# Last tile's scores first in self-attention's drain, and cross-attention's queries and keys projected by batch in two row tiles

### What is the reference?

```python
def reference(x, ctx_2048, ...):
    x = x + _L0_attn_ref(_layernorm(x, axis=-1), ...)
    x = x + _L0_xattn_ref(_layernorm(x, axis=-1), ctx_2048, ..., 64)
    x = x + _L0_ffn_ref(_layernorm(x, axis=-1), ...)
    return x

def _L0_attn_ref(x, ...):                      # 16 heads of 16 features, within a sequence of 64
    q = (x @ q_w.T + q_b)...                   # then rope on q and k
    attn = jnp.einsum('bhqd,bhkd->bhqk', q, k) * scaling
    probs = jax.nn.softmax(attn, axis=-1)
    ...
    return out @ out_w.T + out_b

def _L0_xattn_ref(mask, encodings, ...):       # mask is x: sequence = batch n, 64 rows e, 256 columns t
    x = jnp.transpose(mask, (0, 2, 1))
    qkv = x @ w_in.T + b_in                    # 8 heads of 8 features
    scores = jnp.einsum('bqhd,bkhd->bhqk', q, k) / jnp.sqrt(d)
    band = jnp.abs(idx[:, None] - idx[None, :]) <= local_size
    attn = jax.nn.softmax(jnp.where(band[None, None], scores, neg), axis=-1)
    o = jnp.einsum('bhqk,bkhd->bqhd', attn, v).reshape(n, t, e)
    y = jax.nn.relu(jnp.transpose(o @ w_out.T + b_out, (0, 2, 1))) * encodings
    return jnp.einsum('nit,io->not', y, w_ct) + b_ct[None, :, None]
```

### What does the change do?

In self-attention, step 18 (`TILES + 2`) begins with the scores of the last tile. In step 19 the output product of tile 14, the copy of its turned heads and its residual sum come behind the weighted values of tile 15. The pairs from 7 on use the banks `ps_a` and `ps_b`, and the pairs 8 to 11 move to steps 18 and 19, two in each.

In cross-attention the weights of queries and of keys, which were 128 x 128 with the rows of both batches, are put together by batch: one product for each batch, with K = 64, in the upper or the lower half of the array's rows, so that the output's partitions are queries and keys and the columns are tokens. The tiles projected ahead go on with all 128 rows, one half of which are zeros, into one bank; the eleven of the second block go into `ps_a` and the second half of `ps_c`, the bank of the turned heads. The projection now stands ahead of the transposes of `on`. The parts, the rests and the scratch follow the new order: one partition's write is 1 KB long instead of 512 B, and a stack load reads, for each of its 48 rows, four pieces of 512 B in place of one of 2 KB.

```diff
@@ -219,7 +219,33 @@
+        def products(i, t, s):
+            pe.wait_ge(attT_copied, i + 1)
+            if live(t, 2):
+                pe.wait_ge(v_copied, t - 1)
+            else:
+                want(pe, x1_done, i)
+            for ch in range(2):
+                m = pe.matmul(ps_v[:, 0:D], attT[:, ch, :], c["wo"][:, ch, :], start=(ch == 0), stop=(ch == 1))
+            m.then_inc(y_done, 1)
+        def scores(i, t, s):
+            ahead("tensor", pe, t, "scores free")
+            pe.wait_ge(masked, i + 1)
+            want(pe, sub_done, i)
+            for ch in range(2):
+                for g, b in ((0, 0), (1, 0), (0, 1), (1, 1)):
+                    r = slice(64 * g, 64 * g + 64)
+                    m = pe.matmul(ps_s[64 * b:64 * b + 64, g, D * ch:D * (ch + 1)].rearrange("p (h k) -> p h k", k=SEQ),
+                                  qkT[r, s, ch, 64 * b:64 * b + 64], kTm[r, s, ch, :, 64 * b:64 * b + 64],
+                                  start=True, stop=True)
+            m.then_inc(s_done, 1)
         def body(t, turn, s0):
+            if t == TILES + 2:
+                scores(t - 3, t, (s0 - 3) % SLOTS)
             if live(t, 4):
@@ -255,33 +281,13 @@
                 m.then_inc(qkT_done, 1)
-            if live(t, 3):
-
-                i, s = t - 3, (s0 - 3) % SLOTS
-                ahead("tensor", pe, t, "scores free")
-                pe.wait_ge(masked, i + 1)
-                want(pe, sub_done, i)
-                for ch in range(2):
-                    for g, b in ((0, 0), (1, 0), (0, 1), (1, 1)):
-                        r = slice(64 * g, 64 * g + 64)
-                        m = pe.matmul(ps_s[64 * b:64 * b + 64, g, D * ch:D * (ch + 1)].rearrange("p (h k) -> p h k", k=SEQ),
-                                      qkT[r, s, ch, 64 * b:64 * b + 64], kTm[r, s, ch, :, 64 * b:64 * b + 64],
-                                      start=True, stop=True)
-                m.then_inc(s_done, 1)
+            if live(t, 3) and t < TILES + 2:
+                scores(t - 3, t, (s0 - 3) % SLOTS)
             if t <= TILES:
             ahead("tensor", pe, t, "project")
-            if live(t, 5):
-
-                i, s = t - 5, (s0 - 5) % SLOTS
-                pe.wait_ge(attT_copied, i + 1)
-                if live(t, 2):
-                    pe.wait_ge(v_copied, t - 1)
-                else:
-                    want(pe, x1_done, i)
-                for ch in range(2):
-                    m = pe.matmul(ps_v[:, 0:D], attT[:, ch, :], c["wo"][:, ch, :], start=(ch == 0), stop=(ch == 1))
-                m.then_inc(y_done, 1)
+            if live(t, 5) and t != TILES + 3:
+                products(t - 5, t, (s0 - 5) % SLOTS)
             if live(t, 1):
@@ -293,7 +299,10 @@
             if t in SCORED:
-                pe.wait_ge(sub_done, min(t - 2, TILES))
+                if SCORED[t] < OTHER_BANKS:
+                    pe.wait_ge(sub_done, min(t - 2, TILES))
+                else:
+                    pe.wait_ge(qkT_copied, TILES)
                 ahead("tensor", pe, t, "scores")
@@ -308,6 +317,8 @@
                 m.then_inc(o_done, 1)
+            if t == TILES + 3:
+                products(t - 5, t, (s0 - 5) % SLOTS)
             if live(t, 1):
...
@@ -371,6 +382,11 @@
                     nc.scalar.copy(probT[:, 4 * half:4 * half + 4, :].rearrange("p h t -> p (h t)"), ps_pT[:, half, :]).then_inc(pT_copied, 1)
+            if t == TILES + 3:
+                i, s = t - 5, (s0 - 5) % SLOTS
+                act.wait_ge(attT_done, i + 1)
+                want(act, y_done, i)
+                nc.scalar.copy(attT[:, :, :].rearrange("p c t -> p (c t)"), ps_o[:, 0:2 * P]).then_inc(attT_copied, 1)
             ahead("scalar", act, t, "norm")
...
@@ -462,8 +483,9 @@
 MEASURED = 13
-SCORED = {10: 0, 11: 1, 12: 2, 13: 3, 14: 4, 15: 5, 16: 6, 17: 7, 18: 9, 19: 11}
-SCORED_LATE = {17: 8, 18: 10}
+SCORED = {10: 0, 11: 1, 12: 2, 13: 3, 14: 4, 15: 5, 16: 6, 17: 7, 18: 8, 19: 10}
+SCORED_LATE = {18: 9, 19: 11}
+OTHER_BANKS = 7
 EARLY_SCORES = 2
@@ -524,7 +546,7 @@
     out_bias = sb("b_out_bias", [P, 1])
-    split = sb("split", [P, SLOTS, 2, 3, D], BF16)
+    split = sb("split", [P, SLOTS, 3, 2, D], BF16)
     minus_one = sb("minus_one", [PARTS, 64], BF16)
@@ -534,7 +556,7 @@
-    scratch = nc.dram_tensor("qk_terms", [SLOTS, 2, TERMS, D2, 2, 8, D], BF16, kind="Internal").ap()
+    scratch = nc.dram_tensor("qk_terms", [SLOTS, 2, TERMS, D2, 2, 4, 2, D], BF16, kind="Internal").ap()
     topT = sb("topT", [P, SLOTS, D], BF16)
@@ -620,6 +642,12 @@
+    def pair_banks(j):
+        return ps_s if j < OTHER_BANKS else [ps_a, ps_b]
+    def halves(ps):
+        return [ps[:, n * D:(n + 1) * D] for n in range(2)]
     LAGS = 8
@@ -633,8 +661,8 @@
             step = at[1] - at[0] if len(at) > 1 else 1
-            dst = scratch[s, qk, at[0]:at[-1] + 1:step].rearrange("m d g x t -> (d g x) m t")
-            part = split[:, s, qk, j, :].rearrange("p (o t) -> p o t", o=1).broadcast_to([P, len(at), D])
+            dst = scratch[s, qk, at[0]:at[-1] + 1:step].rearrange("m d g y n t -> (d g y) m (n t)")
+            part = split[64 * qk:64 * qk + 64, s, j, :, :].rearrange("p (o n) t -> p o (n t)", o=1).broadcast_to([64, len(at), 2 * D])
             sp.dma_start(dst, part).then_inc(written[s], 16)
@@ -665,7 +693,7 @@
                     sp.dma_start(stack[qk][64 * g:64 * g + ROWS, s, 4 * n:4 * n + 4, :],
-                                 scratch[s, qk, :, :, g, 4 * n:4 * n + 4, :].rearrange("m d x t -> (m d) x t")).then_inc(stacked[n][s], 16)
+                                 scratch[s, qk, :, :, g, :, n, :].rearrange("m d y t -> (m d) y t")).then_inc(stacked[n][s], 16)
...
@@ -838,12 +866,12 @@
-        def project(i, ps):
+        def project(i, by_batch, rows):
...
             want(pe, rest_done, 2 * i)
-            for qk in range(2):
-                m = pe.matmul(ps[:, qk * D:(qk + 1) * D], c["w_qk"][:, qk, :], z[:, i % Z_SLOTS, :], start=True, stop=True)
+            for n in range(2):
+                m = pe.matmul(by_batch[n], c["w_qk"][rows[n], n, :], z[rows[n], i % Z_SLOTS, :], start=True, stop=True)
             m.then_inc(qk_done, 1)
@@ -873,12 +901,14 @@
                 pe.wait_ge(stacked[n][s], 64 * (i // SLOTS + 1))
+            if j == OTHER_BANKS:
+                pe.wait_ge(topT_copied, 1)
             want(pe, max_done, BOTH * i + u)
             for k in range(2):
-                mask(ps_s[k], b + k)
+                mask(pair_banks(j)[k], b + k)
             for k in range(len(bank_units(b))):
                 for odd in range(2):
-                    m = score(n, b + odd, k, s, ps_s[odd], stack[0], stack[1], ROWS)
+                    m = score(n, b + odd, k, s, pair_banks(j)[odd], stack[0], stack[1], ROWS)
                     if k == len(bank_units(b)) - 1:
...
@@ -905,7 +935,7 @@
             if what == "scores free":
-                pairs = [j for at in (SCORED, SCORED_LATE) for before, j in at.items() if before < t]
+                pairs = [j for at in (SCORED, SCORED_LATE) for before, j in at.items() if before < t and j < OTHER_BANKS]
                 if pairs:
@@ -936,6 +966,7 @@
                 pe.wait_ge(oT_copied, 2 * (i + 1))
+                want(pe, rest_done, 2 * min(t, TILES))
                 want(pe, onT_copied, i)
@@ -946,16 +977,18 @@
                 values(t - 3)
+            if u == 9 and live(t, 0):
+                want(pe, topT_copied, t - 3)
+                want(pe, zT3_copied, t - 7)
+                want(pe, on_done, t - 5)
+                want(pe, onT_copied, t - 6)
+                project(t, two_banks, [slice(0, 64), slice(64, P)])
             if u == 9 and live(t, 6):
...
                 m.then_inc(onT_done, 1)
-            if u == 9 and live(t, 0):
-                want(pe, topT_copied, t - 3)
-                want(pe, zT3_copied, t - 7)
-                project(t, ps_a)
             if u == 11 and live(t, 8):
@@ -1017,18 +1050,18 @@
-        def first_part(i, s, ps):
+        def first_part(i, s, by_batch):
...
             want(act, written[s], WRITES * 16 * (i // SLOTS))
-            for qk in range(2):
-                nc.scalar.activation(split[:, s, qk, 0, :], ps[:, qk * D:(qk + 1) * D], ACT.Identity,
-                                     bias=c["b_qk"][:, qk:qk + 1]).then_inc(part0_done, 1)
+            for n in range(2):
+                nc.scalar.activation(split[:, s, 0, n, :], by_batch[n], ACT.Identity,
+                                     bias=c["b_qk"][:, n:n + 1]).then_inc(part0_done, 1)
...
             act.wait_ge(rest_done, 2 * (i + 1))
-            nc.scalar.copy(split[:, s, :, 1, :], rest[:, s, :, :]).then_inc(part1_done, 1)
+            nc.scalar.copy(split[:, s, 1, :, :], rest[:, s, :, :]).then_inc(part1_done, 1)
...
@@ -1266,6 +1299,7 @@
         ps_c = late_bank("b_ps_c")
+        two_banks = [ps_a[:, 0:D], ps_c[:, D:2 * D]]
         ps_o = late_bank("b_ps_o")
@@ -1727,12 +1761,12 @@
-        out = of_heads(w).reshape(D2, 2, 2, 4, 64)
```

(43 more changed lines are left out.)

### What does the profiler show before the change?

The page is one execution under the profiler, slowest core; times in us unless marked ns, Lnnn a source line. Parts: engine busy times, 40 slices in busy tenths (PEclk is TensorE's granted clock), DMA queues, the critical chain, the costliest instruction groups (busy, mean ns, idle before and its releaser), DMA issues.

```text
span 435.0 us, 15190 instructions
## 1 busy us (share of the span) xinstructions
PE 401.6 (92%) x6188; PEld 270.0 (62%) x6188; DVE 293.5 (67%) x616; ACT 247.0 (57%) x575; POOL 196.7 (45%) x323
## 2 busy tenths in 40 slices
PE   6689998999999887889999999999999999999997
PEld 3346665676666564666777667767666554554575
DVE  1667888788987784767777777777656324249572
ACT  2336676666645433777777787768657564434400
POOL 7646776667664602325455665545313322133200
PEclk9969999999999999999999999999989999999999
DMA  5800025521310000444555455545432000000022
GB/s 180 289 12 15 28 60 164 174 89 36 101 38 2 9 5 2 129 122 145 157 156 156 143 154 158 163 124 157 141 104 64 9 28 2 2 0 0 2 96 97
DMA packets 45915, 38.20 MB, mean 88 GB/s; under 512 B 5270, under 2 KB 38934, under 8 KB 45846
## 3 DMA queue, kind: packets, MB, share of 16 engines
q1 hardware_dynamic: 45846, 37.23, 28.1%
HBM read 21.41 MB, written 15.73 MB: 85 GB/s over the span
## 4 chain that ended last, share of the span: by engine, by line
PE 41%; SPq 6%; ACT 5%; DMA 3%; DVE 3%; issue 2%; POOL 1%; DVEq 0%; POOLq 0%; ACTq 0%
PE b_ps_o L836 8%; PE b_ps_s L1379 4%; SPq L667 4%; PE b_ps_s L1387 4%; PE b_ps_s L815 3%; DMA stack<-top_rows 3%; PE b_ps_t L815 2%; PE b_ps_s L1539 2%; ACT b_prob L1082 2%; PE b_ps_s L823 2%; PE b_ps_t L823 2%; PE b_ps_b L929 2%; SPq L638 1%; PE b_ps_o L966 1%; PE b_ps_c L1539 1%
## 5 line engine op out<-in xcount | busy, mean ns | idle before, releaser
L1136 DVE TENSOR_REDUCE b_top<-b_ps_s 128x2 f32<-128x384 f32 (+1 forms) x192 | 108.8, 592 | 46.2 <-PE b_ps_s L823 44.5
L1082 ACT ACTIVATE b_prob<-b_ps_t 128x384 f32<-128x384 f32 (+1 forms) x192 | 98.6, 532 | 54.4 <-PE b_ps_t L823 54.0
L823 PE MATMUL b_ps_s<-stack 48*64 48x128 bf16 (+1 forms) x1024 | 62.3, 230 | 0.0
L823 PE MATMUL b_ps_t<-stack 51*64 51x128 bf16 (+1 forms) x1024 | 60.6, 229 | 0.0
L823 PEld LDWEIGHTS b_ps_t<-stack 51*64 51x64 bf16 x1024 | 47.8, 107 | 0.0
L823 PEld LDWEIGHTS b_ps_s<-stack 48*64 48x64 bf16 x1024 | 46.1, 107 | 0.1
L836 PE MATMUL b_ps_o<-b_prob,b_v_bd 128*32 128x192 f32 (+1 forms) x1024 | 42.5, 308 | 0.0
L815 PE MATMUL b_ps_s<-band_in,identb 64*64 64x256 bf16 x256 | 34.9, 286 | 6.3 <-DVE prob L408 3.0
L815 PE MATMUL b_ps_t<-band_in,identb 64*64 64x256 bf16 x256 | 34.4, 288 | 3.7 <-DMA stack<-top_rows 2.9
L803 POOL TENSOR_TENSOR g_vare<-g_mv,consts 128x1 f32<-128x1 f32 x16 | 3.4, 212 | 75.0 <-DVE g_mv L1205 75.0
L293 PE MATMUL b_ps_a<-consts,zT 128*128 128x512 f32 x64 | 33.8, 655 | 1.3 <-ACT qkT L362 0.8
(11 more groups left out here) (194 smaller groups left out, 947.8 us busy)
## 6 DMA issues: line engine op xcount, KB each, us to landing
stack<-qk_terms SPq DMA_DIRECT2D x128, 96.0 KB, 2.3
qk_terms<-split SPq DMA_DIRECT2D x32, 192.0 KB, 2.5
qk_terms<-split SPq DMA_DIRECT2D x32, 128.0 KB, 2.1
consts<-in_consts SPq DMA_DIRECT2D x4, 630.5 KB, 4.9
xres<-in_x SPq DMA_DIRECT2D x16, 128.0 KB, 2.2
qk_terms<-split SPq DMA_DIRECT2D x32, 64.0 KB, 1.8
enc<-in_ctx SPq DMA_DIRECT2D x16, 128.0 KB, 2.2
out<-b_prob SPq DMA_DIRECT2D x8, 256.0 KB, 2.1
```

The costliest lines, as they stand in the source:

```text
L823: m = pe.matmul(ps[64 * x:64 * x + 64, col:col + w], left[r, s, at, 64 * kb:64 * kb + 64], right[r, s, at, tok:tok + w], start=False, stop ...
L1082: nc.scalar.activation(prob[:, n, START[b]:START[b] + COLS[b]], ps_t[u % 2][:, 0:COLS[b]], ACT.Exp, scale=float(D2) ** -0.5).then_inc(exp_ ...
L1136: nc.vector.tensor_reduce(dst, src, AX.X, ALU.max).then_inc(max_done, 1)
```

### What were the times without the change?

| | before |
|---|---|
| time, median of 3 runs | 438.62 us (434.6 to 443.34) |
| profiled execution | 436.79 us, span 435.0 us |
| granted TensorE clock, mean | 0.984 |
| PE busy | 401.6 us (92%) |
| DVE busy | 293.5 us (67%) |
| ACT busy | 247.0 us (57%) |
| POOL busy | 196.7 us (45%) |
| chain that ended last, by engine | PE 41%, SPq 6%, ACT 5%, DMA 3%, DVE 3% |
| DMA packets | 45915, 38.20 MB; under 512 B 5270, under 2 KB 38934, under 8 KB 45846 |

### What happened to the run time?

The edit cost 1.2% of the run time.

| | before | after |
|---|---|---|
| median of 20 runs of each | 434.52 us | 440.23 us |
| ratio | | 1.0116, 95% interval 1.0088 to 1.0145 |
| profiled execution, span | 435.0 us | 439.1 us |
| granted TensorE clock, mean | 0.984 | 0.977 |
| chain that ended last | PE 41%, SPq 6%, ACT 5%, DMA 3% | PE 36%, SPq 9%, DMA 8%, ACT 3% |

The account below looks back on a forecast made before the run. The prediction took TensorE to set most of the step in the steady part, with self-attention's drain as the other stretch that matters. It summed 438.6 - 4 - 2.5, layout at 0, to about 432 us, between 425 and 439.

Parts of the forecast that it names:

- a shorter drain of self-attention: Self-attention after its last full step: last scores start about 3.4 us earlier; 4 us off, between 2.5 and 5.5.
- a shorter projection of queries and keys: Steady part: two products overlap, about 0.45 us instead of 0.86, in roughly half of eleven steps; 2.5 us off.
- the new layout of the transfers: Scratch writes in half as many pieces, stack loads in four of 512 bytes, same bytes: 0, give or take 3 us.
- the prediction's strongest way to a slower kernel: Stack loads' smaller pieces hold up queue; tops land 1.5 us later in eleven steps, +16.5 us, about 449; slower 0.09.

### Why was the prediction wrong?

The prediction was 432 us, 6.5 us below a median of 438.62 us from three runs; 20 runs of each kernel gave 440.23 us after the change and 434.52 before, ratio 1.0116. It added up three terms: 4 us for a shorter drain of self-attention, 2.5 us for a shorter projection of queries and keys, and nothing, give or take 3 us, for the new layout of the transfers. The first two had the right sign on their own stretch; the third decided the outcome. With the whole change but all transfers as they were before, the kernel took 428.27 us (ratio 0.9855), so the transfers cost 2.6%, about 11 us.

**The main cause.** The new layout writes the parts of queries and keys to the scratch in DRAM from 64 partitions each instead of 128. With this alone added to the shortened drain, the kernel went from 428.28 to 436.01 us (ratios to the kernel before 0.9787 and 1.0016, so 2.3% or 10 us by the ratios, 7.7 us by the medians); an issue of such a write on the queue of SP rose from 0.432 to 0.607 us, its time to landing from 2.2 to 2.7 us. There are six such writes in each step, 6 x 0.175 = 1.05 us of queue time. Over ten full turns the queue was issuing for 10.10 of 12.19 us before the whole change and for 11.89 of 13.11 us after it, and TensorE's waits for the loads of queries, keys and maxima grew from 8.9 to 29.2 us. The write of the maxima's rows, which nothing in the change touches, landed in 2.4 us instead of 1.7, and with the writes from 64 partitions alone also in 2.4. The step that failed is this one: the prediction reckoned the write layout by bytes and pieces ("half as many pieces, of twice the length"), put it at nothing, and did not ask what half the partitions would do. The length of the runs did not matter: from 64 partitions in runs of 512 B it was 436.54 us. Whether the longer issue or the later landing costs more, no run separates.

The Trainium skill's page "SBUF — State Buffer", section "Door 1: The DMA port swizzle", says that DMA bandwidth goes by how many of SBUF's ports the partitions reach, and that partitions 0 to 63, or 64 to 127, reach half of them. The later landing agrees in its direction (192 KB in 2.9 us after the change, 2.5 before); the port itself is seen in no run here.

**The loads in pieces** were the prediction's strongest way to a slower kernel, and they are the second cause, not the first. Four pieces of 512 B for each row, in place of one run of 2 KB, raised a load's landing from 2.3 to 2.7 us; added to the shortened drain alone they took the kernel from 428.28 to 430.48 us, within the intervals of each other. The prediction had the maxima's rows land 1.5 us later behind them; with the pieces alone it was 0.2 us (1.9 instead of 1.7). In the full change, taking the pieces out brought 1.0116 down to 0.9920, about 8 us. So the same delay cost about 2 us or about 8. In the first case the queue was issuing for 86% of its turns, in the second for 91%; that its slack decides is the likely reading, and no run shows it by itself.

Side by side, as ratios to the kernel before, all with the shortened drain: 0.9787 with the old transfers, 0.9837 with the pieces alone, 1.0016 with the new writes alone (0.9920 when the new projection is there too, on another chip), 1.0116 with both and the new projection. The writes cost 1.3 to 2.3% beside whole loads and 2.8% beside loads in pieces, the pieces 0.5% beside the old writes and 1.0 to 2.0% beside the new ones. The order of the two causes holds; their sizes are not known better than this.

**The drain** was forecast at 4 us and became 4.8 us shorter. The last tile's scores started 0.15 us behind the subtraction that they need, and not 3.60: these 3.45 us are the mechanism that was forecast (3.4 us), and that step was right. The other 1.3 us were not forecast. In the trace of the kernel before, TensorE's granted clock was 0.66 from 161 to 166 us of the drain, and 1.00 in the whole drain after the change; the transposes of the last tile's probabilities took 1.84 us before (first row) and 1.10 after (second row):

```profile
161.70 1.84 PE L231 MATMUL ps_pT<-consts,prob 128*128 128x128 f32 x8
157.32 1.10 PE L257 MATMUL ps_pT<-consts,prob 128*128 128x128 f32 x8
```

With the drain alone the kernel took 428.28 us against 437.22 (ratio 0.9787, 0.9712 to 0.9861), which is more than these 4.8 us. Where the rest comes from stays open; the mean granted clock was higher too (median over the executions 0.992, against 0.984 before), and how much of the rest goes with that is not shown.

**The projection** was to fall from 0.86 to 0.45 us and fell to 0.62. The two products did overlap as forecast, 0.01 us apart, but their second parts started 0.32 us behind the first ones, where before one part followed the other every 0.22 us; why is not shown. The term was to give 2.5 us, from about six of the eleven steps; at the 0.24 us that it measured, six steps are 1.4 us. With the transfers of before, the whole new projection gave nothing measurable (428.27 us, against 428.28 with the drain alone), and the chain then passed through it in one step only. That term was mis-sized.

**Clock.** Where TensorE had waited for the maxima's rows, part of its work then ran at the lower of its two levels (1.2 instead of 2.4 GHz). Entries of the chain after the change:

```profile
315.92 2.43 DMA stack<-top_rows
...
319.67 2.29 PE b_ps_o L864 x32
```
against the same 32 products elsewhere in that chain:
```profile
202.50 1.22 PE b_ps_o L864 x32
```

The windows view puts the granted clock at 0.72 from 313 to 325 us, and at 0.50 during those 2.29 us. In the chain of the kernel before, these products took over 2 us once in the block of cross-attention, after the change three times, each time behind a wait of over 2.3 us for the maxima's rows. So a part of the loss, about 1 us for each of the two groups more, is the clock that fell behind the waits.

### What carries over to other kernels?

When a projection is packed tighter on the engines, look at what becomes of the partitions of its result: a store from half the partitions cost 0.175 us more on the issuing queue and 0.5 us more to land, at the same bytes, and with six in each step a queue that was issuing for 83% of its turns came to 91%, with no time left in four turns of ten. Before changing a layout, add up the issues of one turn of the queue and compare them with the step; here, with little to spare, even an unchanged write landed 0.7 us later, and a second delay that cost about 2 us alone cost about 8. Try the parts of a change one by one: here the drain by itself was 2.1% faster than the kernel before, and the rest took more than that away.

### Unexpected in the hardware

- A write of the same bytes from 64 partitions instead of 128 was slower to issue (0.607 against 0.432 us, medians of 96) as well as to land (2.7 against 2.2 us), also when there were as many runs of 512 B as before (0.617 and 2.9 us).
- A load in pieces of 512 B, four times as many, landed 0.4 us later than in runs of 2 KB (2.7 against 2.3 us), and its issue hardly changed (0.443 against 0.423 us).
- Two float32 products in two row tiles, each with half the rows, took 0.62 us in the chain, against 0.86 for two with all rows one behind the other: they ran side by side, 0.01 us apart, and saved 0.24 us, not half.
